# Attention's first group: scores from fp32 q in four row groups in place of split and stacked bf16

## The chip, the cores and the metric

One Trainium2 chip, all 8 cores. Each core runs the same program on its own 2 of 16 batches and shares nothing with the others. The metric is the device time of one launch, in microseconds, and it is that of the slowest core.

## The reference

An attention over 512 positions adds its result to x, and a GRU over 256 steps then adds its own. Only the attention is touched. Queries, keys and values are one and the same projection q; a key that the mask turns off gets -1e30, and a query that it turns off gets a row of equal weights.

```python
q = xt @ Wq.T                                    # 8 heads of 32
scores = scale * jnp.einsum('bhqd,bhkd->bhqk', qh, qh)
logits = (scores * cmask + (1.0 - cmask) * NEG) * rmask
attn = jax.nn.softmax(logits, axis=-1)
ctx = jnp.einsum('bhqk,bhkd->bhqd', attn, qh)
x = x + ctx_of_all_heads @ Wo.T                  # transposed back
x = x + gru(cond_2048, x, W_ih, W_hh, b_ih, b_hh)
```

## The kernel before

A core's attention is four groups, each of one batch and four heads of 32 columns (128 together). A group goes through three phases: it is projected and its q prepared; its row maxima are found by products that are thrown away (the "peeks"); and its scores are made, turned into exponentials and weighed. The engines work on neighbouring groups at a time. In a stage named after group G, TensorE makes the scores of G and, between the tiles, the peeks of G + 1, by a list of places (PEEKS), while group G + 2 is projected. Two stages ahead of the first have no scores to make: in the first, groups 0 and 1 are projected; in the second, group 0's peeks run.

q is masked by VectorE (`mask`, L399, from the PSUM bank `small` and the broadcast mask columns) and then split into three bf16 parts, high, middle and low (`split`, L214 to L218, and GpSimd's L316 for the low one). SyncE copies the parts into stacks (`stack_first` and `stack_second`, L237): for each head, 128 rows that hold four pairs of parts, and 67 more that hold the rest, two rows for the maximum and one for the mask. A peek (L482) is one bf16 product over the first 128 rows, 128 keys by 512 queries. A tile of scores is that product (L495) and a second one over the 67 rows (L502) into the same bank. There are 16 peeks and 16 tiles in a group, four heads by four blocks of 128 keys. VectorE reduces each peek to a column of maxima (L407). TensorE turns the 16 columns (L490), VectorE splits them into two bf16 parts (L412, L414), and SyncE writes them into the second stack (`place_max`, L265). ScalarE makes the exponentials (L378), GpSimd sums them (L327), and TensorE weighs the values with them (L512), four heads in four column groups.

Ahead of group 0's scores TensorE multiplies zeros (`keep_busy`, L457, 128x512 bf16): 10 products at the start, 6 behind each of the first two projections, 14 behind them, one behind each of group 0's peeks, and 12 inside its first tile. Group 0's peeks use four PSUM banks, those of the other groups two; scores use two. SyncE issues its transfers in the order in which `_(sp)` lists them, each behind its waits: weights, x, mask columns, mask rows, identity, output weights, then the stacks of group 0, those of group 1, the maxima of group 0, the loads of the next batch, and so on.

Of the kernel before, what the change touches and what calls it, by code (L numbers as in the profile page):

```python
# [18 lines left out]
P = 128  # L19
# [3 lines left out]
T = 512  # L23
# [14 lines left out]

PEEKS = [0, 2, 2, 3, 5, 5, 7, 8, 10, 12, 13, 15, 16, 16, 16, 16, 16]
P_RING = 3  # L40
ADDS = (KT - 1) * HG
# [81 lines left out]
def attention(nc, ctx, io, xT, ident, pre):  # L123
# [57 lines left out]
    hi_made, rest_made, mid_made, lo_made = sem("hi_made"), sem("rest_made"), sem("mid_made"), sem("lo_made")  # L181
    stacked1, stacked2 = ([sem(f"stacked{n}_{i}") for i in range(2)] for n in (1, 2))
    v_turned, v_copied = sem("v_turned"), sem("v_copied")
    peek_done, peek_used = sem("peek_done"), sem("peek_used")
# [18 lines left out]
    def peek_bank(G, s):  # L203

        banks = peek + score if G.n == 0 else peek
        return banks[s % len(banks)], len(banks)

    def split(eng, G):

        eng.wait_ge(q_masked, G.n + 1)  # L210
        hi, mid = q_hi[G.side], q_mid[G.side]
        wait(eng, stacked2[G.side], STACKED2 * G.turn)
        wait(eng, stacked1[G.side], STACKED1 * G.turn)
        eng.tensor_copy(hi[:, :], q_live[:, :]).then_inc(hi_made, 1)  # L214
        eng.wait_ge(hi_made, G.n + 1)
        eng.tensor_tensor(q_live[:, :], q_live[:, :], hi[:, :], ALU.subtract).then_inc(rest_made, 1)
        eng.wait_ge(rest_made, G.n + 1)
        eng.tensor_copy(mid[:, :], q_live[:, :]).then_inc(mid_made, 1)  # L218

    @block.sync  # L220
    def _(sp):
# [10 lines left out]
        def stack(G, part, made, places, done):  # L232

            sp.wait_ge(made, G.n + 1)
# [12 lines left out]
        def stack_second(G):  # L247
# [8 lines left out]
            for buffers, row in ((keys2, dead), (qrys2, live)):  # L256
                sp.dma_start(buffers[G.third][MASK_AT:MASK_AT + 1, :, :],
                             row[G.batch:G.batch + 1, :].rearrange("o (h t) -> o h t", h=1)
                             .to_broadcast([1, HG, T])).then_inc(stacked2[G.side], 16)

        def place_max(G):

            for part, made, at in ((max_hi, maxhi_made, MAX_AT), (max_lo, maxlo_made, MAX_AT + 1)):
                sp.wait_ge(made, G.n + 1)
                sp.dma_start(qrys2[G.third][at:at + 1, :, :], part[:, :]).then_inc(max_in, 16)  # L265

        for G in stages:
# [4 lines left out]
            if projected.n == 0:  # L272
                sp.dma_start(wq[:, :, :], io["wq"].rearrange("(g p) n -> p g n", p=P)).then_inc(wq_in, 16)
                load_x(projected)
                load_mask(projected)
                sp.dma_start(mask_rows, io["mask"]).then_inc(mrow_in, 16)
                sp.dma_start(ident[:, :], io["ident"]).then_inc(const_in, 16)
                sp.dma_start(wo[:, :, :], io["wo"].rearrange("(g p) n -> p g n", p=P)).then_inc(const_in, 16)
            if projected.exists:
                stack_first(projected)  # L280
                if after.n != 0:
                    stack_second(projected)
            if after.exists:
                place_max(after)
# [12 lines left out]
    def _(pool):  # L297
        for buffer in keys2:

            pool.memset(buffer[MAX_AT:MAX_AT + DK, :, :], -1.0).then_inc(keys2_set, 1)  # L300
        pool.wait_ge(keys2_set, len(keys2))
        pool.memset(ones[:, :], 1.0).then_inc(ones_made, 1)

        for G in stages:
# [3 lines left out]
            if projected.n == 1:  # L308
                split(pool, projected)
            if projected.exists:  # L310
                pool.wait_ge(mid_made, projected.n + 1)
                side = projected.side
                if projected.n > 1:
                    pool.wait_ge(stacked1[side], STACKED1 * projected.turn)
                    pool.wait_ge(stacked2[side], STACKED2 * projected.turn)
                pool.tensor_tensor(q_lo[side][:, :], q_live[:, :], q_mid[side][:, :], ALU.subtract).then_inc(lo_made, 1)  # L316
# [22 lines left out]
    def _(act):  # L339
# [21 lines left out]
        for G in stages:  # L361
# [5 lines left out]
            for i in range(KT):  # L367
                for h in range(HG):
                    if G.exists:
                        act.wait_ge(score_done, TILES * G.n + HG * i + h + 1)  # L370
                        if h == 0:

                            wait(act, round_done, KT * G.n + i - P_RING + 1)
                            if i >= P_RING:
                                act.wait_ge(added, ADDS * G.n + READ_BY[i - P_RING])
                            elif before.exists:
                                act.wait_ge(added, ADDS * before.n + READ_BY[i - P_RING + KT])
                        act.activation(probs[:, place(G, i), h, :], score[h % 2][:, :], ACT.Exp,  # L378
                                       scale=SCALE).then_inc(probs_made, 1)
# [12 lines left out]
    def _(dve):  # L392
        dve.memset(idle[:, :], 0.0).then_inc(idle_set, 1)

        def mask(G):
            dve.wait_ge(q_done, G.n + 1)
            dve.wait_ge(mask_in, 16 * (G.batch + 1))
            wait(dve, lo_made, G.n)
            dve.tensor_tensor(q_live[:, :], small[:, :], mask_cols[:, :], ALU.mult).then_inc(q_masked, 1)  # L399

# [28 lines left out]
        for G in stages:  # L429
            before, after, projected = G.shift(-1), G.shift(1), G.shift(2)  # L430
            if projected.n == 0:
                mask(projected)
                split(dve, projected)

                dve.wait_ge(mrow_in, 16)
                dve.tensor_copy(live[:, :], mask_rows).then_inc(live_made, 1)
                dve.tensor_scalar(mask_rows, mask_rows, -1.0, None, ALU.add).then_inc(dead_made, 1)
                dve.wait_ge(dead_made, 1)
                dve.tensor_scalar(dead[:, :], mask_rows, BIG, None, ALU.mult).then_inc(dead_made, 1)
                mask(projected.shift(1))  # L440
            else:
                for i in range(KT):
# [11 lines left out]
    def _(pe):  # L454
# [4 lines left out]
        def project(G):  # L459
            wait(pe, v_copied, G.n)  # L460
            wait(pe, maxlo_made, G.n - 1)
            for k in range(NG):
                pe.wait_ge(x_in[k], 16 * (G.batch + 1))
                mm = pe.matmul(small[:, :], wq[:, k, P * G.half:P * G.half + P], x_proj[:, k, :],
                               start=(k == 0), stop=(k == NG - 1))
# [8 lines left out]
        def peeks(G, first, last):  # L474

            if first == 0 and last > 0:
                pe.wait_ge(stacked1[G.side], STACKED1 * (G.turn + 1))
            for s in range(first, last):
                i, h = s // HG, s % HG
                bank, banks = peek_bank(G, s)  # L480
                wait(pe, peek_used, TILES * G.n + s + 1 - banks)
                pe.matmul(bank[:, :], keys1[G.third][:, h, times(i)], qrys1[G.third][:, h, :],  # L482
                          start=True, stop=True).then_inc(peek_done, 1)
                if G.n == 0:
                    keep_busy(1)

        def turn_max(G):
            pe.wait_ge(peek_used, TILES * (G.n + 1))
            pe.wait_ge(v_copied, min(G.n + 2, GROUPS))
            pe.transpose(small[0:HG * KT, 0:P], row_max[:, :], ident[:, :]).then_inc(max_turned, 1)  # L490

        def score_tile(G, i, h):

            wait(pe, probs_made, TILES * G.n + HG * i + h - 1)
            pe.matmul(score[h % 2][:, :], keys1[G.third][:, h, times(i)], qrys1[G.third][:, h, :],  # L495
                      start=True, stop=False)
            if i == 0 and h == 0:
                if G.n == 0:
                    keep_busy(12)
                pe.wait_ge(max_in, PLACED * (G.n + 1))  # L500
# [4 lines left out]
        def weigh(G, i):  # L505
# [5 lines left out]
            for h in range(HG):  # L511
                mm = pe.matmul(pv[DK * h:DK * h + DK, :], vals[G.third][:, i, h:P:HG], probs[:, place(G, i), h, :],  # L512
                               start=(i == 0), stop=(i == KT - 1))
# [48 lines left out]
        for G in stages:  # L562
            before, after, projected, done = G.shift(-1), G.shift(1), G.shift(2), G.shift(-2)
            if projected.n == 0:
                for early in (projected, projected.shift(1)):
                    project(early)
                    keep_busy(6)
                    if early.n == 0:
                        pe.wait_ge(const_in, 32)
                    turn_values(early)  # L570
                keep_busy(14)
                continue
            if G.n == GROUPS:
                break
            for i in range(KT):
                for h in range(HG):
                    if G.exists:
                        score_tile(G, i, h)
                    if after.exists:
                        peeks(after, PEEKS[HG * i + h], PEEKS[HG * i + h + 1])  # L580
# [8 lines left out]
                if i >= 1 and G.exists:  # L589
                    weigh(G, i - 1)  # L590
                if i == 2 and after.exists:
                    turn_max(after)
# [493 lines left out]
```

## Time and profile before

| | |
|---|---|
| median of three runs | 909.75 us (908.95 to 910.24) |
| the profiled execution | 911.0 us |
| its span, on its slowest core (3) | 909.1 us |
| spans of the other cores | 904.0 to 907.8 us |
| TensorE, VectorE, ScalarE, GpSimd busy | 95%, 56%, 49%, 21% |
| mean granted TensorE clock, by core | 0.995 to 0.998 of 2.4 GHz |

The attention takes the first 120 us or so of the span and the GRU the rest. All times below are microseconds from the start of core 3's span. A busy TensorE isn't a TensorE at its peak, because products overlap and their ends are modelled. An fp32 product shows as two records, each with its own load of weights.

### The profile page before, as it was taken

The page shows a single profiled execution, that of the slowest core. Times are in us where ns is not written, and L with a number is a line of the kernel's source. Part 1 is how long each engine was busy: PE and PEld are TensorE (multiplying, and loading weights), DVE is VectorE, ACT ScalarE, POOL GpSimd, SP SyncE. Part 2 cuts the span into 40 slices and gives each one's busy share as a digit, 9 for nine tenths or more (in the row PEclk, how much of TensorE's full clock was granted, in tenths as well). Part 3 has the DMA queues.
Part 4 walks back from the last instruction along what each step waited for, and adds up shares of the span by engine and source line. Part 5 has one row for each costly group of instructions (what it writes and reads, how often), then busy time and mean ns, then how long its engine had stood idle before and what let it go on. Part 6 is the DMA issues. An engine that isn't in the chain of part 4 may idle for free.

```text
span 909.1 us, 58572 instructions; the slowest of 8 cores (904.0 to 909.1 us)
## 1 busy us (share of the span) xinstructions
PE 861.6 (95%) x26140; PEld 675.7 (74%) x26140; DVE 510.8 (56%) x2672; ACT 447.5 (49%) x2439; POOL 195.2 (21%) x612
## 2 busy tenths in 40 slices
PE   7898989999999999999999999999999999999997
PEld 3222368888888888878888888888888878787776
DVE  3767437555555555555555555555555555555554
ACT  1254545545454555554555555545455555545453
POOL 6276821111111111111111121111111211111111
PEclk9999999999999999999999999999999999999999
DMA  7785200000000000000000000000000000000000
GB/s 138 129 188 154 97 25 9 9 4 14 5 13 5 14 5 13 16 13 5 13 4 14 4 6 13 16 14 4 14 4 13 5 14 16 13 4 13 5 5 14
DMA packets 13919, 24.20 MB, mean 27 GB/s; under 512 B 1858, under 2 KB 10722, under 8 KB 13668
## 3 DMA queue, kind: packets, MB, share of 16 engines
q1 hardware_dynamic: 13668, 20.46, 9.9%
q8 instruction: 205, 3.36, 1.5%
q14 instruction: 46, 0.38, 0.1%
HBM read 9.91 MB, written 1.05 MB: 12 GB/s over the span
## 4 chain that ended last, share of the span: by engine, by line
PE 67%; DVE 12%; ACT 5%; issue 2%; ACTq 0%
PE zn_sums L976 33%; PE r_sums L976 29%; DVE turned L894 4%; DVE n_pairs L899 4%; ACT z_triples L856 3%; PE gi_sum L951 3%; DVE states L913 3%; ACT h_triples L859 2%; PE gi_sum L957 1%; DVE turned_z L901 1%; PE y_turned L969 0%; ACT L840 0%; ACT y_rows L834 0%; DVE y L737 0%; ACT r_sums L825 0%
## 5 line engine op out<-in xcount | busy, mean ns | idle before, releaser
L976 PE MATMUL zn_sums<-whh,states 128*2 128x128 f32 x16384 | 545.1, 273 | 0.2
L976 PEld LDWEIGHTS zn_sums<-whh,states 128*2 128x2 f32 x16384 | 411.8, 85 | 38.6 <-issue 1.0
L976 PE MATMUL r_sums<-whh,states 128*2 128x128 f32 x8192 | 319.3, 273 | 27.5 <-DVE states L913 25.9
L976 PEld LDWEIGHTS r_sums<-whh,states 128*2 128x2 f32 x8192 | 194.3, 85 | 101.0 <-DVE states L913 91.8
L784 POOL COPY h_triples<-states 128x4 f32<-128x4 f32 x512 | 97.0, 190 | 652.3 <-DVE states L913 652.3
L894 DVE STREAM_TRANSPOSE turned<-r_sums 128x64 f32<-128x64 f32 x256 | 67.9, 265 | 249.0 <-PE r_sums L976 249.0
L851 ACT ACTIVATE turned<-turned 128x4 f32<-128x4 f32 x256 | 41.0, 160 | 276.2 <-DVE turned L894 276.2
L856 ACT ACTIVATE z_triples<-turned_z 128x4 f32<-128x4 f32 x512 | 107.2, 209 | 101.5 <-DVE turned_z L901 101.5
L899 DVE STREAM_TRANSPOSE n_pairs<-zn_sums 128x64 f32<-128x64 f32 x512 | 155.5, 304 | 2.0 <-PE zn_sums L976 1.8
L913 DVE TENSOR_TENSOR_SCAN states<-z_triples,h_triples 128x12 f32<-128x12 f32 x512 | 94.0, 184 | 89.7 <-ACT h_triples L859 63.0
L901 DVE STREAM_TRANSPOSE turned_z<-zn_sums 128x64 f32<-128x64 f32 x512 | 106.4, 208 | 0.0
L907 DVE TENSOR_TENSOR_SCAN turned<-turned,n_pairs 128x8 f32<-128x8 f32 x512 | 92.9, 181 | 0.1
L859 ACT ACTIVATE h_triples<-turned 128x8 f32<-128x8 f32 x512 | 91.6, 179 | 0.0
L828 ACT ACTIVATE zn_sums<-odd_seeds 128x128 f32<-128x128 f32 x256 | 69.3, 271 | 0.0
L828 ACT ACTIVATE zn_sums<-even_seeds 128x128 f32<-128x128 f32 x254 | 68.7, 271 | 0.0
L378 ACT ACTIVATE probs<-score 128x512 f32<-128x512 f32 x64 | 36.7, 598 | 57.8 <-PE score L502 57.7
L894 DVE STREAM_TRANSPOSE late_turned_r<-r_sums 128x64 f32<-128x64 f32 x256 | 59.5, 232 | 0.0
L407 DVE TENSOR_REDUCE row_max<-peek 128x1 f32<-128x512 f32 x56 | 35.6, 685 | 21.3 <-PE peek L482 21.2
L851 ACT ACTIVATE turned<-late_turned_r 128x4 f32<-128x4 f32 x256 | 45.6, 178 | 0.0
L951 PE MATMUL gi_sum<-wih,xT 128*32 128x256 f32 x512 | 39.2, 379 | 0.0
L825 ACT ACTIVATE r_sums<-odd_seeds 128x128 f32<-128x128 f32 x128 | 35.1, 274 | 0.0
L327 POOL TENSOR_TENSOR total<-total,probs 128x512 f32<-128x512 f32 x28 | 35.0, 1285 | 0.3 <-ACT probs L378 0.3
(91 smaller groups left out, 419.4 us busy)
## 6 DMA issues: line engine op xcount, KB each, us to landing
wih<-in_wih SPq DMA_DIRECT2D x4, 768.0 KB, 7.4
whh<-in_whh SPq DMA_DIRECT2D x4, 768.0 KB, 7.3
keys<-q_hi SPq DMA_DIRECT2D x12, 128.0 KB, 4.1
qrys<-q_hi SPq DMA_DIRECT2D x12, 128.0 KB, 4.3
even_seeds<-seed_rows SPq DMA_DIRECT2D x16, 96.0 KB
odd_seeds<-seed_rows SPq DMA_DIRECT2D x16, 96.0 KB
x_proj<-in_x SPq DMA_DIRECT2D x4, 256.0 KB, 3.8
keys<-q_mid SPq DMA_DIRECT2D x8, 128.0 KB, 4.5
```

The source lines that it names most:

```text
L784: pool.tensor_copy(h_triples[p][:, :, :, 1], states[:, t, p, :, :, 2]).then_inc(triples_made[p], 1)
L828: act.activation(zn_sums[p][:, 0:PAIR], seeds_of(t)[:, PAIR * (p + 1):PAIR * (p + 2)], ACT.Copy).then_inc(zn_seeded[p], 1)
L851: act.activation(r_pairs[p].rearrange("p (b c i) -> p b c i", b=B, i=2)[:, :, :, 1], turned_r[p][:, 0:B, :], ACT.Sigmoid).then_inc(pairs_m ...
L856: act.activation(z_triples[p][:, :, :, 2], turned_z[p][:, 0:B, :], ACT.Sigmoid)
L859: act.activation(h_triples[p][:, :, :, 0:3:2].rearrange("p b c i -> p (b c) i"), n_pre[p].rearrange("p (m i) -> p m i", i=2)[:, :, 1:2].to ...
L894: return dve.transpose(turned_r[p][:, :, :].rearrange("p o c -> p c o"), r_sums[t % 2][:, GATE * p:GATE * (p + 1)]).then_inc(r_turned[p], 1)
L899: dve.transpose(n_pairs[p][:, t:t + DK // B, :, :, 0].rearrange("p s b c -> p c (s b)"), zn_sums[p][:, GATE:PAIR]).then_inc(pairs_made[p], 1)
L901: dve.transpose(turned_z[p][:, :, :].rearrange("p o c -> p c o"), zn_sums[p][:, 0:GATE]).then_inc(z_turned[p], 1)
L907: dve.tensor_tensor_scan(n_pre[p], r_pairs[p], flat(n_pairs[p][:, t, :, :, :]), 0.0, ALU.mult, ALU.add).then_inc(npre_made[p], 1)
L913: dve.tensor_tensor_scan(flat(states[:, t + 1, p, :, :, :]), flat(z_triples[p]), flat(h_triples[p]), 0.0, ALU.mult, ALU.add).then_inc(stat ...
L951: mm = pe.matmul(gi_sum[i % 2][DK * j:DK * j + DK, 0:2 * PAIR], xT[:, f, BLOCK * n:BLOCK * n + BLOCK, :].rearrange("p s b -> p (s b)"), wi ...
L976: mm = pe.matmul(bank[DK * j:DK * j + B, 0:PAIR], states[:, t, k // PC, :, k % PC, 2], whh[:, k, j, at:at + PAIR], start=False, stop=(k == ...
```

## The change

Group 0 alone is treated in another way; groups 1 to 3 keep their splits and stacks.

- q of group 0 is masked into `q_first`, fp32, and stays there (in the buffer of `inv_sum`). Its columns are ordered head by head, by a weight of its own, `wq_first` (half the size of wq, kept in `total`), which is loaded ahead of x; the whole wq is now loaded behind the mask rows, ahead of the identity.
- A peek of group 0 is an fp32 product over the 32 rows of its head, with `q_first` as both operands. The four heads lie on four groups of 32 rows.
- A tile of its scores is that product and a bf16 one over three rows per head (two of the maximum, one of the mask) from `last_keys` and `last_qrys`. Its scores use four banks.
- The mask rows are prepared by GpSimd in place of VectorE, and SyncE places eight rows of them (`mask_first`) where group 0's stacks were; the maxima go out in two transfers as before.
- The peeks of group 0 are moved up: TensorE runs them between the two projections and the turned values of groups 0 and 1, and VectorE takes six maxima ahead of group 1's mask and ten behind it. The zero products between them are gone; 12 remain, behind the turned maxima.

```diff
+AHEAD = HG + 2
-        self.side, self.turn = n % 2, n // 2
+        self.side, self.turn = (n - 1) % 2, (n - 1) // 2
+    last_keys = sb("last_keys", [P, T], BF16)
+    last_qrys = sb("last_qrys", [P, T], BF16)
+    wq_first = total[:, 0, 0:NG * P].rearrange("p (g n) -> p g n", g=NG)
+    q_first = inv_sum
+    def score_bank(G, h):
+        return (score + [psum_p, final])[h] if G.n == 0 else score[h % 2]
+    def head(h):
+        return slice(DK * h, DK * h + DK)
...  SyncE
+        def mask_first():
+            sp.wait_ge(last_set, 1)
+            sp.wait_ge(dead_made, 2)
+            sp.wait_ge(live_made, 1)
+            for rows, row in ((last_keys, dead), (last_qrys, live)):
+                for h in range(HG):
+                    sp.dma_start(rows[DK * h + 2:DK * h + 3, :], row[0:1, :]).then_inc(last_in, 16)
+        def place_first_max():
+            for part, made, at in ((max_hi, maxhi_made, 0), (max_lo, maxlo_made, 1)):
+                sp.wait_ge(made, 1)
+                sp.dma_start(last_qrys[at:P:DK, :], part[:, :]).then_inc(max_in, 16)
-                sp.dma_start(wq[:, :, :], io["wq"].rearrange("(g p) n -> p g n", p=P)).then_inc(wq_in, 16)
+                sp.dma_start(wq_first, io["wq_first"].rearrange("(g p) n -> p g n", p=P)).then_inc(wq_in, 16)
                 load_x(projected)
                 load_mask(projected)
                 sp.dma_start(mask_rows, io["mask"]).then_inc(mrow_in, 16)
+                sp.dma_start(wq[:, :, :], io["wq"].rearrange("(g p) n -> p g n", p=P)).then_inc(wq_in, 16)
-            if projected.exists:
+            if projected.n == 0:
+                mask_first()
+            elif projected.exists:
                 stack_first(projected)
-            if after.exists:
+            if after.n == 0:
+                place_first_max()
+            elif after.exists:
                 place_max(after)
...  GpSimd
+        pool.memset(last_keys[:, :], -1.0).then_inc(last_set, 1)
+        pool.wait_ge(mrow_in, 16)
+        pool.tensor_copy(live[:, :], mask_rows).then_inc(live_made, 1)
+        pool.tensor_scalar(mask_rows, mask_rows, -1.0, None, ALU.add).then_inc(dead_made, 1)
+        pool.wait_ge(dead_made, 1)
+        pool.tensor_scalar(dead[:, :], mask_rows, BIG, None, ALU.mult).then_inc(dead_made, 1)
...  VectorE
-                split(dve, projected)
-                dve.wait_ge(mrow_in, 16)
...
+                maxima(projected, 0, AHEAD)
                 mask(projected.shift(1))
+            elif after.n == 0:
+                maxima(after, AHEAD, TILES)
...  TensorE, peeks
-                pe.matmul(bank[:, :], keys1[G.third][:, h, times(i)], qrys1[G.third][:, h, :],
-                          start=True, stop=True).then_inc(peek_done, 1)
                 if G.n == 0:
-                    keep_busy(1)
+                    keys, qrys = q_first[head(h), times(i)], q_first[head(h), :]
+                else:
+                    keys, qrys = keys1[G.third][:, h, times(i)], qrys1[G.third][:, h, :]
+                pe.matmul(bank[:, :], keys, qrys, start=True, stop=True).then_inc(peek_done, 1)
+        def first_scores(i, h):
+            wait(pe, probs_made, HG * (i - 1) + h + 1)
+            bank = score_bank(Group(0), h)
+            pe.matmul(bank[:, :], q_first[head(h), times(i)], q_first[head(h), :], start=True, stop=False)
+            if i == 0 and h == 0:
+                pe.wait_ge(last_in, 16 * 2 * HG)
+                pe.wait_ge(max_in, PLACED)
+            pe.matmul(bank[:, :], last_keys[DK * h:DK * h + 3, times(i)], last_qrys[DK * h:DK * h + 3, :],
+                      start=False, stop=True).then_inc(score_done, 1)
...  weigh
+                of_head = head(h) if G.n == 0 else slice(h, P, HG)
...  the first stages
-                for early in (projected, projected.shift(1)):
-                    project(early)
-                    keep_busy(6)
-                    if early.n == 0:
-                        pe.wait_ge(const_in, 32)
-                    turn_values(early)
-                keep_busy(14)
+                later = projected.shift(1)
+                project(projected)
+                peeks(projected, 0, HG)
+                pe.wait_ge(const_in, 32)
+                turn_values(projected)
+                peeks(projected, HG, AHEAD)
+                pe.wait_ge(wq_in, 32)
+                project(later)
+                peeks(projected, AHEAD, AHEAD + 2)
+                turn_values(later)
+                peeks(projected, AHEAD + 2, TILES)
+                turn_max(projected)
+                keep_busy(12)
                 continue
...  the inputs
+        "wq_first": np.asarray(L0_cond_Wq).T[:, 0:P],
```

## Rows read from the trace of the kernel before

**Rows 1.** The page, part 1: busy time, share of the span, instructions by engine

```profile
PE 861.6 (95%) x26140; PEld 675.7 (74%) x26140; DVE 510.8 (56%) x2672; ACT 447.5 (49%) x2439; POOL 195.2 (21%) x612
```

**Rows 2.** Chain of waits, 100 to 140 us: start, length, what

```profile
123.11 1.77 PE gi_sum L951 x32
```

**Rows 3.** Timeline to 45 us: start, length, engine, line, operation, output, inputs, count, [idle before]

```profile
3.54 0.43 SPq L278 DMA_DIRECT2D wo<-in_wo  x1
...
8.66 0.69 DVE L399 TENSOR_TENSOR q_live<-small,mask_cols 128x512 f32<-128x512 f32 x1 [7.53 <-DMA mask_cols<-in_mask]
...
9.84 0.69 SPq L237 DMA_DIRECT2D keys<-q_hi  x1
...
10.13 0.63 PE L471 MATMUL small<-ident,q_all 128*128 128x128 f32 x4 [0.99 <-ACT q_all L343]
...
10.79 0.60 ACT L348 ACTIVATE vals<-small 128x512 f32<-128x512 f32 x1 [0.81 <-PE small L471]
...
11.44 1.98 PE L464 MATMUL small<-x_proj,wq 128*128 128x512 f32 x4 [0.69 <-ACT vals L348]
...
13.46 0.69 DVE L399 TENSOR_TENSOR q_live<-small,mask_cols 128x512 f32<-128x512 f32 x1 [0.40 <-PE small L464]
...
19.44 0.39 PE L482 MATMUL peek<-qrys,keys 128*128 128x512 bf16 x1 [0.92 <-DMA keys<-q_lo]
...
19.86 1.29 DVE L407 TENSOR_REDUCE row_max<-peek 128x1 f32<-128x512 f32 x2 [5.71 <-PE peek L482]
...
28.25 1.28 DVE L407 TENSOR_REDUCE row_max<-score 128x1 f32<-128x512 f32 x2
...
29.58 0.28 PE L490 MATMUL small<-ident,row_max 128*16 128x128 f32 x1 [1.78 <-DVE row_max L407]
...
32.59 0.39 PE L502 MATMUL score<-qrys,keys 67*128 67x512 bf16 x1
```

**Rows 4.** Windows: us, busy PE, PEld, DVE, ACT, POOL (count), clock, DMA share, GB/s

```profile
2.00:4.00 2.00, 2.00 (x6) 0.76 (x5) 0.00 (x0) 0.02 (x1) 2.00 (x2) 1.00 0.88 270
...
26.00:28.00 2.00, 1.80 (x7) 0.33 (x6) 2.00 (x4) 0.00 (x0) 0.00 (x0) 1.00 1.12 143
```

**Rows 5.** Timeline, weight loads of one projection's second and third record

```profile
11.98 0.19 PEld L464 LDWEIGHTS small<-x_proj,wq 128*128 128x128 f32 x1 [0.24 <-issue]
...
12.41 0.19 PEld L464 LDWEIGHTS small<-x_proj,wq 128*128 128x128 f32 x1 [0.24 <-issue]
```

**Rows 6.** Timeline around one weighing; windows of its line alone: PE, PEld (in flight)

```profile
49.67 1.09 PE L512 MATMUL pv<-probs,vals 128*32 128x512 f32 x8
...
50.70 0.28 PE L490 MATMUL small<-ident,row_max 128*16 128x128 f32 x1
...
49.70:49.80 0.10, 0.10 (x4) 0.10 (x8) 1.00 1.21 164
...
50.10:50.20 0.10, 0.10 (x8) 0.00 (x0) 1.00 1.11 164
```

**Rows 7.** List of DMA issues: count, KB each, us from issue to landing

```profile
wo<-in_wo SPq DMA_DIRECT2D x1, 256.0 KB, 5.9
```

**Rows 8.** Timeline, GpSimd: split of the second group's q

```profile
14.22 0.61 POOL L214 CAST q_hi<-q_live 128x512 bf16<-128x512 f32 x1 [1.88 <-DVE q_live L399]
...
16.82 1.15 POOL L316 TENSOR_TENSOR q_lo<-q_live,q_mid 128x512 bf16<-128x512 f32 x1
```

**Rows 9.** Timeline, stage of the first group's scores

```profile
38.76 0.69 DVE L399 TENSOR_TENSOR q_live<-small,mask_cols 128x512 f32<-128x512 f32 x1 [2.06 <-issue]
...
41.75 0.61 PE L482 MATMUL peek<-qrys,keys 128*128 128x512 bf16 x1 [2.62 <-DVE row_max L407]
...
54.16 0.39 PE L495 MATMUL score<-qrys,keys 128*128 128x512 bf16 x1
```

**Rows 10.** Windows, columns as in group 4

```profile
42.00:44.00 2.00, 2.00 (x6) 0.77 (x5) 1.30 (x3) 0.60 (x1) 2.00 (x3) 0.50 1.01 169
```

**Rows 11.** Timeline, ScalarE: two exponentials

```profile
52.74 1.09 ACT L378 ACTIVATE probs<-score 128x512 f32<-128x512 f32 x2 [0.21 <-PE score L502]
```

More of the change, by code:

```diff
@@ L232, in stack @@
         def stack(G, part, made, places, done):
-            sp.wait_ge(made, G.n + 1)
+            sp.wait_ge(made, G.n)
             for buffers, quarter in places:
@@ L309, in _ @@
                 split(pool, projected)
-            if projected.exists:
-                pool.wait_ge(mid_made, projected.n + 1)
+            if projected.exists and projected.n > 0:
+                pool.wait_ge(mid_made, projected.n)
                 side = projected.side
-                if projected.n > 1:
-                    pool.wait_ge(stacked1[side], STACKED1 * projected.turn)
-                    pool.wait_ge(stacked2[side], STACKED2 * projected.turn)
+                wait(pool, stacked1[side], STACKED1 * projected.turn)
+                wait(pool, stacked2[side], STACKED2 * projected.turn)
                 pool.tensor_tensor(q_lo[side][:, :], q_live[:, :], q_mid[side][:, :], ALU.subtract).then_inc(lo_made, 1)
@@ L397, in mask @@
             dve.wait_ge(mask_in, 16 * (G.batch + 1))
-            wait(dve, lo_made, G.n)
-            dve.tensor_tensor(q_live[:, :], small[:, :], mask_cols[:, :], ALU.mult).then_inc(q_masked, 1)
+            wait(dve, lo_made, G.n - 1)
+            out = q_first if G.n == 0 else q_live
+            dve.tensor_tensor(out[:, :], small[:, :], mask_cols[:, :], ALU.mult).then_inc(q_masked, 1)
         def maxima(G, first, last):
@@ L463, in project @@
                 pe.wait_ge(x_in[k], 16 * (G.batch + 1))
-                mm = pe.matmul(small[:, :], wq[:, k, P * G.half:P * G.half + P], x_proj[:, k, :],
+                weights = wq_first[:, k, :] if G.n == 0 else wq[:, k, P * G.half:P * G.half + P]
+                mm = pe.matmul(small[:, :], weights, x_proj[:, k, :],
                                start=(k == 0), stop=(k == NG - 1))
@@ L476, in peeks @@
             if first == 0 and last > 0:
-                pe.wait_ge(stacked1[G.side], STACKED1 * (G.turn + 1))
+                if G.n == 0:
+                    pe.wait_ge(q_masked, 1)
+                else:
+                    pe.wait_ge(stacked1[G.side], STACKED1 * (G.turn + 1))
             for s in range(first, last):
@@ L497, in score_tile @@
             if i == 0 and h == 0:
-                if G.n == 0:
-                    keep_busy(12)
                 pe.wait_ge(max_in, PLACED * (G.n + 1))
@@ L511, in weigh @@
             for h in range(HG):
-                mm = pe.matmul(pv[DK * h:DK * h + DK, :], vals[G.third][:, i, h:P:HG], probs[:, place(G, i), h, :],
+                of_head = head(h) if G.n == 0 else slice(h, P, HG)
+                mm = pe.matmul(pv[DK * h:DK * h + DK, :], vals[G.third][:, i, of_head], probs[:, place(G, i), h, :],
                                start=(i == 0), stop=(i == KT - 1))
@@ L578, in _ @@
                         score_tile(G, i, h)
-                    if after.exists:
+                    if after.exists and after.n > 0:
                         peeks(after, PEEKS[HG * i + h], PEEKS[HG * i + h + 1])
@@ L590, in _ @@
                     weigh(G, i - 1)
-                if i == 2 and after.exists:
+                if i == 2 and after.exists and after.n > 0:
                     turn_max(after)
```

15 lines of the change are left out of this document (8 added, 7 removed).

## The prediction

> **What bounds the kernel now.** I read the page first, for what fills the span: TensorE is busy for 95% of it [rows 1], and nearly all of that is the recurrence. The chain of waits shows where the recurrence begins: its first product, of the inputs with their weights, runs at 123.11 us [rows 2], and from there one step follows the other to the end. The diff touches nothing behind that point, so what the attention saves or loses ahead of 123 us is what the whole program saves or loses. The profiled execution took 911.0 us, 909.1 of it span on core 3; it lies 1.25 us over the median of 909.75, so I take differences from its trace and set them against the median.
>
> The timeline of the first 33 us comes next. The first q is masked at 8.66, when the mask columns land. Then SyncE issues the stacks from 9.84, and the first peek can only start at 19.44, behind the last of eight. Sixteen maxima follow on VectorE in pairs, from 19.86 to 29.53 (28.25 and 1.28): 9.67 us, 0.605 each. The maxima are turned at 29.58, and the first tile of scores closes at 32.59 [rows 3]. So ten of these 33 us are spent moving split copies of q, and VectorE paces the next ten.
>
> **The start of the first group, after.** I go along the new order, engine by engine.
>
> The first mask stays at 8.66. It waits for the mask columns, whose queue now has the small first weight ahead of it: 128 KB in place of 256, but in as many packets of half the size. 2 KB packets moved at 270 GB/s and 1 KB packets at 143 [rows 4], so a packet of either size costs about the same, and I estimate no gain; at most 128 KB at 270 GB/s, 0.5 us.
>
> Masked q is there at 9.35 (8.66 and 0.69) and four peeks start at 9.4. An fp32 product over 512 columns is two records, 0.43 us apart [rows 5], so 0.86 us of streaming; a bf16 one is a single pass, half a record, 0.215. No matmul in this trace uses row groups. The nearest rows are the column groups of the weighing: eight records, four heads, in 1.09 us, with four running at first and all eight in flight when the second halves begin [rows 6]. Four heads side by side cost what one costs. I take the same for four row groups, because banks and rows differ per head just as columns did; the other bound is one after the other, 3.44 us. The first four maxima are then there at 10.5, and VectorE works from 10.5 to 12.95.
>
> The Trainium skill, in "TensorE: Matmul & The Clock Gate", Part 3, gives four row tiles of 512 columns a measured speedup of 3.07; no run here shows it. By that the four peeks would take 1.12 us (an estimate), which would not move what follows.
>
> TensorE next waits for identity and output weights. The latter landed 5.9 us after their issue at 3.54 [rows 3, 7], that is at 9.44; a whole 256 KB now goes ahead of them, 1.85 us at 143 GB/s [rows 4], so 11.3 to 11.7. Turning the values takes 0.63, ScalarE copies them in 0.6, and the second group's projection (1.98, all [rows 3]) ends at 14.75, against 13.42 now. Its mask starts at 14.8 in place of 13.46 [rows 3]. Peeks 4 and 5 sit in front of the projection and their maxima end at 14.2, so VectorE is free for it. It costs the second group 1.35 us.
>
> The ten remaining maxima: 6 and 7 run until 16.75. The turned values of the second group wait for ScalarE's copy of q and end at 16.85, so peeks 8 and on give their first result at 17.8, and eight maxima at 0.605 end at 22.65. VectorE stays the pace, since one bank is refilled every 2.4 us and an fp32 peek needs about 1.1. Turning the maxima to the landed low half took 3.01 us (29.58 to 32.59 [rows 3]); here 22.7 and 3.0 give 25.7.
>
> Three others end nearly as late. TensorE has 12 fillers (2.6 us) and the first half of the first tile (0.86) behind the turned maxima: 26.4. SyncE waits for VectorE's old mask rows, now made on GpSimd: a copy of 0.61 and two operations that I bound by 0.61 and 1.15 [rows 8], from about 9 on (their load stands behind the columns'), so done at 10.8 to 12. Eight one-row transfers follow, each up to 0.69 to issue like the first stack [rows 3], until 16 to 17.5. The second group's split runs on GpSimd as before, 1.35 later: its first third at 16.2, its last at 19.3 (17.97 and 1.35 [rows 8]). So the stack of the second group, and the maxima queued behind it on SyncE, is held by nothing but those eight issues: first issue near 16.6, and eight stacks took 9.6 us from the first issue to the peek now (9.84 to 19.44 [rows 3]), so 26.2, at worst 27.1. That wait stands behind the first tile on TensorE, where the second group's peeks follow. I take 26.4 for the close of the first tile, against 32.59: **6.2 us gained**, between 5.5 and 7.
>
> **The scores of the first group, after.** Now the stage lasts from 32.59 to the next group's first tile at 54.16, 21.57 us [rows 3, 9]. It is not full: the third group's mask waits for its columns until 38.76, and TensorE then stands 2.62 us behind VectorE at 41.75 [rows 9]; behind that the clock was granted at 0.50, 1.2 GHz, from 42 to 44 us [rows 10]. Its own work is 16 tiles of two bf16 products (6.9), 16 peeks (3.4), a projection (1.7), values (0.5) and three weighings (2.6): 15 us.
>
> After, a tile is 0.86 and 0.215. The peeks of the second group, on all rows, stand between the tiles: by the list of places the 16 tiles fall into 11 runs (3, 3, 4 and 1 in the four rounds), and within a run I let the heads overlap. Eleven runs of 1.075 are 11.8. Each change between row groups and the whole array costs a drain: from the weighing's last stream (49.67 and 0.86) to the next product at 50.70 are 0.17 us [rows 6], which I take 22 times, 3.7. The sum is 11.8 + 3.4 + 1.7 + 0.5 + 2.6 + 3.7 = 23.7, less 0.9 for the half tile that ran before the start, and 1.6 at the end, as the next group's first tile waits for the fifteenth of the exponentials, 0.545 each on ScalarE [rows 11], of which the last four now come together. That gives 24.4: **2.9 us lost**. The waits for the mask columns (their load is issued behind the maxima, so it moves with them) and for VectorE lie inside these drains and streams now. Without drains the stage would be bound by VectorE as it is now, a loss of about 0; with the heads serial inside a run it would be 3.5 more (next part).
>
> "TensorEngine Tiling (Array Packing)", Key Properties, in the Trainium skill also says that changing the tiling mode drains TensorE; the 0.17 us of [rows 6] agrees.
>
> Taken at nothing: the contiguous value columns (their loads hide under streams), the later groups (the same orders, all shifted), the GRU's weights (issued in step with the attention and far ahead of 123 us). Sum: 6.2 - 2.9 = 3.3 us gained, 907.7 for the profiled execution, **906.5** against the median.
>
> **The rivals.** (1) *Row groups don't overlap.* Peeks then come every 0.86 and TensorE paces them: the ten after the second projection end at 26.7, the first tile closes at 30.4 (gain 2.2); the stage pays 16 tiles instead of 11 runs, 5.4 more, a loss of 8.3. Net 6 slower: 916. It decides when four peeks take over 2.4 us. Against it: the column groups of [rows 6]. For it: no row here has row groups.
> (2) *A short product blocks its neighbour.* If TensorE starts in order, the three-row product must wait for its own head's fp32 one, and the next head's waits behind it; a run of n tiles costs 0.86 n. That adds 0.86 for each of two pairs and 2.6 for the last run, 4.3, of which ScalarE's pace hides some: 3.5. Net 0.2 slower, 910. The records of [rows 6] speak against it: the second half of one head did not hold the first half of the next. "TensorE: Matmul & The Clock Gate", Part 3, in the Trainium skill states that matmuls start and end strictly in order. By that rule, with the two halves issued head by head, the trace does not agree.
> (3) *Drains are cheap or hidden.* Net 6.2 faster: 903.5. The stage's idle 6 us now speak for it.
> (4) *The clock falls where fillers are gone.* The fillers between the peeks and behind the projections are removed; the stall of 2.62 us in [rows 9] preceded 1.2 GHz [rows 10], and the new start has idle stretches of 1 to 2 us. Projections, values and runs at half speed add 2 to 3: net 1 faster, 908.8.
>
> **How the numbers follow.** Forecast 45% (906.5, own range 905 to 908.2), (1) 15%, (2) 15%, (3) 15%, (4) 10%. The range 902.5 to 911.5 leaves out (1) and the far end of (3). A measurement tells about 0.2%, 1.8 us, from no change: faster is (3) and most of the forecast with a little of (4), 58%; same is (2), the rest of (4) and the forecast's edge, 22%; slower is (1) and the bad end of (2), 20%.
>
> **What would show it.** Right: four peeks within 1.2 us from 9.4, the last maximum near 22.7, the first tile closed near 26.4, the next group's near 51, the first product of the recurrence near 119.8. Wrong: peeks 0.86 apart (1); in the last round, tiles 0.86 apart (2); no gap around the peeks in the stage (3); 0.50 in the clock ahead of 26 us (4). A first tile far behind the turned maxima would mean that SyncE's eight small transfers or the stacks hold it.

## The result: 914.35 us, slower than before

The changed kernel takes 914.35 us, the median of nine runs (910.62 to 916.45), against 909.67 for the kernel before in nine (908.01 to 910.25). The ratio is 1.0054, 95% interval 1.0037 to 1.007: slower by about half a per cent, where 906.5 was forecast. In some executions two or more cores have a lower granted clock in the recurrence; the comparisons leave those executions out, and in e5's profile the spans of cores 6 and 7, where it happened, are not read.

The page of the profiled execution (914.35 us; slowest core 2, span 912.6 us), part 1 and the clock line of part 2:

```profile
PE 868.1 (95%) x26122; PEld 677.3 (74%) x26130; DVE 506.7 (56%) x2666; ACT 445.7 (49%) x2439; POOL 198.8 (22%) x615
...
PEclk8879999999999999999999999999999999999999
```

TensorE's share is that of [rows 1]. What is new stands in the first slices: the granted clock is below full in the first three. The timeline of core 2 (start, length, engine, line, operation, output, inputs, count) has the steps of the forecast:

```profile
9.61 0.70 PE L527 MATMUL peek<-inv_sum 32*128 32x512 f32 x2 [2.56 <-DVE inv_sum L440]
...
9.63 0.70 PE L527 MATMUL score<-inv_sum 32*128 32x512 f32 x2
...
10.69 0.87 PE L509 MATMUL small<-ident,q_all 128*128 128x128 f32 x4
10.77 1.29 DVE L448 TENSOR_REDUCE row_max<-peek 128x1 f32<-128x512 f32 x2 [1.21 <-PE score L527]
...
14.12 3.78 PE L502 MATMUL small<-x_proj,wq 128*128 128x512 f32 x4
...
25.99 0.38 PE L532 MATMUL small<-ident,row_max 128*16 128x128 f32 x1 [1.27 <-DVE row_max L448]
...
26.59 3.62 PE L494 MATMUL final<-idle 128*128 128x512 bf16 x8 [0.22 <-issue]
...
32.39 0.38 PE L542 MATMUL score<-last_qrys,last_keys 3*128 3x512 bf16 x1
...
33.23 0.69 PE L538 MATMUL score<-inv_sum 32*128 32x512 f32 x1
33.24 0.69 PE L538 MATMUL psum_p<-inv_sum 32*128 32x512 f32 x1
...
34.19 0.38 PE L542 MATMUL score<-last_qrys,last_keys 3*128 3x512 bf16 x1
34.20 0.38 PE L542 MATMUL psum_p<-last_qrys,last_keys 3*128 3x512 bf16 x1
34.51 0.39 PE L527 MATMUL peek<-qrys,keys 128*128 128x512 bf16 x1
...
61.03 0.38 PE L556 MATMUL score<-qrys,keys 67*128 67x512 bf16 x1
```

Peeks start at 9.61 and not at 19.44 [rows 3], and the first maximum follows at 10.77, as planned. But the second projection takes 3.78 us instead of 1.98 [rows 3], and eight of the twelve zero products behind the turned maxima take 3.62. The first tile closes at 32.39, only 0.2 us ahead of the 32.59 of [rows 3], and the next group's first tile at 61.03 (L556, the second product). The windows of the same core (us, busy time of PE, PEld, DVE, ACT, POOL with counts, granted clock, DMA share, GB/s) say why:

```profile
14.00:16.00 2.00, 2.00 (x4) 0.85 (x4) 0.91 (x2) 0.00 (x0) 0.00 (x0) 0.50 0.02 2
...
28.00:30.00 2.00, 2.00 (x6) 0.62 (x5) 0.00 (x0) 0.00 (x0) 0.00 (x0) 0.50 0.42 95
...
50.00:52.00 2.00, 2.00 (x5) 0.40 (x4) 0.59 (x1) 0.60 (x1) 0.59 (x2) 0.50 0.66 80
52.00:54.00 2.00, 2.00 (x3) 0.37 (x3) 0.69 (x2) 0.00 (x0) 0.80 (x1) 0.50 0.00 0
```

All four stretches run at 0.50, 1.2 GHz, and TensorE is busy through all of them. Core 3 of the same execution shows the plan nearly undisturbed at first:

```profile
12.65 1.98 PE L502 MATMUL small<-x_proj,wq 128*128 128x512 f32 x4
...
22.96 0.38 PE L532 MATMUL small<-ident,row_max 128*16 128x128 f32 x1 [0.79 <-DVE row_max L448]
...
28.91 0.38 PE L542 MATMUL score<-last_qrys,last_keys 3*128 3x512 bf16 x1
...
54.26 0.38 PE L556 MATMUL score<-qrys,keys 67*128 67x512 bf16 x1
```

To compare cores and kernels I take three stretches of each: up to the first tile's close (the head), from there to the close of the next group's first tile (the stage), and the rest of the attention. The mean granted clock of a window gives the time spent at 1.2 GHz ("low clock"), twice the missing share times its length; the clock is given in hundredths, so this is good to about 0.3 us. For the stage of cores 2 and 3:

```profile
32.39:61.03 28.64, 27.82 (x97) 7.76 (x96) 13.11 (x22) 9.78 (x18) 12.28 (x10) 0.82 0.54 81
...
28.91:54.26 25.35, 24.69 (x98) 7.24 (x97) 13.11 (x22) 9.79 (x18) 12.30 (x10) 0.93 0.58 89
```

Core 2 has 2 x 0.18 x 28.64 = 10.3 us of low clock in 28.64, core 3 has 3.5 in 25.35. In the same way, by core of the profiled executions:

| | before | changed |
|---|---|---|
| first tile closed | 32.5 to 34.4 | 27.9 to 29.1, core 2 32.4 |
| low clock from 9 us to it | 0 to 3.4 us | 3.4 to 7.0, core 2 13.6 |
| stage, by its low clock | 19.5 (0), 21 to 21.8 (3.5), 23.1 and 23.4 (7) | 25.4 (3.5), 26.3 and 26.6 (6.8), 28.6 (10.3, five cores) |
| recurrence begins | 119.8 to 122.9 | 120.3 to 125.1, core 2 127.1 |

On cores 0, 1 and 3 the recurrence begins at 120.3 to 121.3, early in the range of before; on the other five it begins at 123.7 to 127.1, and the slowest core is the metric.

### The profile page after: what moved, and what is told of

Its sections match the earlier page's. It is cut to its first block, busy times and chain, and to the rows that moved or that the text cites. A ratio compares the mean times of both kernels' runs of the same rounds, so it can differ in the third digit from the quotient of the medians.

```text
span 912.6 us, 58533 instructions; the slowest of 8 cores (905.1 to 912.6 us)
## 1 busy us (share of the span) xinstructions
PE 868.1 (95%) x26122; PEld 677.3 (74%) x26130; DVE 506.7 (56%) x2666; ACT 445.7 (49%) x2439; POOL 198.8 (22%) x615
## 4 chain that ended last, share of the span: by engine, by line
PE 67%; DVE 12%; ACT 5%; issue 2%; ACTq 0%
PE zn_sums L1037 33%; PE r_sums L1037 29%; DVE turned L955 4%; DVE n_pairs L960 4%; ACT z_triples L917 3%; PE gi_sum L1012 3%; DVE states L974 3%; ACT h_triples L920 2%; PE gi_sum L1018 1%; DVE turned_z L962 1%; PE y_turned L1030 0%; ACT L901 0%; ACT y_rows L895 0%; DVE y L798 0%; ACT r_sums L886 0%
## 5 line engine op out<-in xcount | busy, mean ns | idle before, releaser
L418 ACT ACTIVATE probs<-score 128x512 f32<-128x512 f32 x56 | 32.1, 597 | 51.9 <-PE score L556 27.3
```

## Experiments

Theory A: the row groups do what was forecast for them, and what the forecast lacks is TensorE's clock. It falls twice on every core: in the head, where the zero products between the peeks are gone, and in the stage, where single tiles on 32 of 128 rows follow one another and TensorE has hardly any idle time (27.82 of 28.64 us busy on core 2). Its rivals: the falls have nothing to do with the rows (idle stretches, fp32 products, or the many changes between row groups and the whole array), or the clock has no part in the loss and the stage is simply too long.

### e1: zero products back in the head

```diff
                 project(projected)
+                keep_busy(6)
                 peeks(projected, 0, HG)
...
-                peeks(projected, AHEAD + 2, TILES)
+                for s in range(AHEAD + 2, TILES, 2):
+                    peeks(projected, s, s + 2)
+                    keep_busy(1)
                 turn_max(projected)
```

> The changed kernel with zero products put back ahead of the first group's scores only: 6 behind the first projection and one behind each pair of the last eight peeks. Theory A (the clock at 1.2 GHz is what the forecast lacked, and in the head it falls because the zero products between the peeks are gone): no low clock from 9 to 28 us on most cores, the turned maxima at 23 to 23.5 (pairs and a zero product cost up to 0.85 us), the first tile closed near 26.5 to 27 instead of 28 to 32, and the slowest core 1.5 to 3 us faster than the changed kernel, 911 to 913; the fall in the stage of the scores (44 to 54 us) stays. Rival (all falls come from the idle stretches of the head): the fall in the stage goes too, and the time is 906 to 907. Rival (the clock has no part in it): first tile and total as in the changed kernel, 914.

911.05 us, the median of nine runs (before on this chip 908.25; ratio 1.0048, 1.002 to 1.0075). Windows of its slowest core, head and stage:

```profile
9.00:27.40 18.40, 16.67 (x66) 5.86 (x64) 11.77 (x20) 2.39 (x4) 11.86 (x9) 1.00 0.46 76
27.40:57.62 30.22, 29.56 (x98) 8.29 (x96) 13.11 (x22) 9.78 (x18) 12.28 (x10) 0.77 0.63 98
```

The head is at full clock and the tile closes at 27.40, 3.76 us behind the turned maxima (23.64); on five of eight cores there is no low clock in it, on the other three 3.5 us. The stage keeps its falls on every core, 6.9 to 13.9 us, so the rival that blames idle stretches for all of them is out, and the gain in the head is partly lost again behind it.

### e2 and e10: four heads side by side in the stage

```diff
-                    if after.exists and after.n > 0:
+                    if after.exists and after.n > 1:
                         peeks(after, PEEKS[HG * i + h], PEEKS[HG * i + h + 1])
...
+                first, last = (PEEKS[HG * i], PEEKS[HG * i + HG]) if after.n == 1 else (0, 0)
+                split_at = last if i == 0 else min(first + 2, last)
+                peeks(after, first, split_at)
                 if i == 0 and projected.exists and projected.n > 1:
                     project(projected)
...
                     weigh(G, i - 1)
+                peeks(after, split_at, last)
                 if i == 2 and after.exists and after.n > 0:
                     turn_max(after)
```

> The changed kernel with the second group's peeks of the first scoring stage moved out from between the four heads' tiles: each round makes its four tiles side by side (4 runs instead of 11), then two peeks, then the projection, turned values or weighing, then the other peeks. Theory A (single tiles on 32 of 128 rows cost 1.38 us of TensorE each and leave three quarters of the rows still, behind which the clock falls without any idle time): the stage from the first tile's close to the next group's first tile shrinks from 25 to 28 us to 18.5 to 20, the low clock in it shortens or goes, and the slowest core is at 906 to 909. Rival (the stage is paced by VectorE's mask and maxima): it stays near 24, total 912 or more.

> The kernel of e2 (bunched peeks, no zero products in the head) again, since too few runs of e2 were left for an interval. Theory A: 3 to 6 us faster than the kernel before, some 1 to 3 us behind the 901.55 of e3, and with more spread, since the head still falls to 1.2 GHz for 3.4 to 13.5 us per core.

e2 took 904.22 us. e10 took 902.66 to 907.76 in the five runs compared; the ratio to before is 0.9968 (0.995 to 0.9985). Core 7 of e2:

```profile
9.00:27.54 18.54, 16.38 (x65) 6.22 (x61) 11.09 (x19) 1.84 (x4) 10.61 (x9) 0.91 0.49 91
27.54:47.68 20.14, 15.21 (x94) 4.40 (x87) 12.73 (x22) 9.04 (x18) 12.13 (x10) 1.00 0.75 119
```

The stage is 20.1 us on all eight cores, at full clock on all, in both runs. The head still falls, for 3.3 to 13.5 us. So order alone takes the falls out of the stage and makes the change a small gain. It does so with more idle time in the stage, not less: TensorE is busy for 15.21 of 20.14 us.

### e3: both edits, a version that beats both kernels

> Both edits together. Theory A: the gains add, no low clock ahead of 28 us, little behind; 903 to 906, below the kernel before. Rival (the falls come at random and any order has them): 909 to 912.

901.55 us (901.47 to 902.13) against 908.25: ratio 0.9927, 0.9912 to 0.9942. Core 3's timeline, and the stage of core 2 in a window:

```profile
27.30 0.37 PE L542 MATMUL score<-last_qrys,last_keys 3*128 3x512 bf16 x1
...
33.07 0.70 PE L538 MATMUL score<-inv_sum 32*128 32x512 f32 x2
33.09 0.69 PE L538 MATMUL psum_p<-inv_sum 32*128 32x512 f32 x1
33.10 0.69 PE L538 MATMUL final<-inv_sum 32*128 32x512 f32 x1
...
48.39 0.38 PE L556 MATMUL score<-qrys,keys 67*128 67x512 bf16 x1
```

```profile
27.30:49.19 21.89, 15.33 (x96) 4.42 (x87) 12.64 (x22) 9.35 (x18) 12.45 (x11) 1.00 0.84 151
```

Seven of eight cores close the first tile at 26.8 to 27.8 with no low clock ahead of it, one at 29.25; the stage has none on any core. Four heads start within 0.03 us of each other. The recurrence begins at 113.5 to 116.1, on the slowest core 6.9 us sooner than before. That is better than Theory A's own 903 to 906.

### e4: all 128 rows, nothing else moved

```diff
-                    keys, qrys = q_first[head(h), times(i)], q_first[head(h), :]
+                    keys, qrys = q_first[:, times(i)], q_first[:, :]
...
-            pe.matmul(bank[:, :], q_first[head(h), times(i)], q_first[head(h), :], start=True, stop=False)
+            pe.matmul(bank[:, :], q_first[:, times(i)], q_first[:, :], start=True, stop=False)
```

> The changed kernel with each peek and each tile's fp32 product of the first group taken over all 128 rows of q instead of the 32 of its head (so the heads are not told apart in the first group's scores). Nothing overlaps then: peeks 0.86 us apart, each tile of scores 1.28 with its changes of mode, stage near 29 us. Theory A (the clock falls because only a quarter of the rows works while TensorE is busy): no low clock in the stage of the scores and none while the peeks run. Rival (the clock falls for another reason that lies in this stage, such as fp32 products, the changes of mode or what the other engines do): low clock from about 44 to 54 us as in the changed kernel, on all cores, and a stage of over 33 us.

The stage is 29.2 us on every core, and its clock is full on every core:

```profile
30.18:59.40 29.22, 29.22 (x98) 9.24 (x97) 13.29 (x22) 10.53 (x18) 15.36 (x13) 1.00 0.72 130
```

```profile
30.93 1.02 PE L538 MATMUL score<-inv_sum 128*128 128x512 f32 x2
31.89 0.39 PE L542 MATMUL score<-last_qrys,last_keys 3*128 3x512 bf16 x1
32.20 1.13 PE L538 MATMUL psum_p<-inv_sum 128*128 128x512 f32 x2
```

This stage has the same fp32 products, the same three-row products, no fewer changes of mode, and the same order; only the rows of the fp32 products differ. The clock does not fall in it. It also shows what the row groups are worth: without them a tile takes 1.27 us from the one to the next (30.93 to 32.20) and the peeks end 3 to 6 us later on seven of the eight cores. In the head, two cores still had 3.3 us of low clock, six none; there the expectation held for most and not for all. That head has no zero products between its peeks either, as in the changed kernel, where every core had 3.4 us or more. So this kernel is slow for another reason, with 916.47 us.

### e7: a quarter of the rows in the kernel before

```diff
-                pe.matmul(bank[:, :], keys1[G.third][:, h, times(i)], qrys1[G.third][:, h, :],
+                pe.matmul(bank[:, :], keys1[G.third][0:DK, h, times(i)], qrys1[G.third][0:DK, h, :],
...
-            pe.matmul(score[h % 2][:, :], keys1[G.third][:, h, times(i)], qrys1[G.third][:, h, :],
+            pe.matmul(score[h % 2][:, :], keys1[G.third][0:DK, h, times(i)], qrys1[G.third][0:DK, h, :],
```

> The kernel before with the first product of every tile of scores and every peek, in all four groups, taken over 32 of the 128 rows of the stacks (three of the four pairs of parts are left out of it), at the same size, order and count. Theory A (rows at work set the clock while TensorE is busy): more and longer stretches of 1.2 GHz than the 3.4 to 6.8 us per core of the kernel before, in the later stages too (54 to 115 us), and a time 3 to 10 us longer. Rival (fp32 or the changes between row groups and the whole array bring the clock down): low clock as before, time within 2 us of it.

953.02 us against 908.42 (median of four): 44.6 longer, far beyond the expected 3 to 10. Windows of its slowest core, and of the kernel before in nearly the same places:

```profile
55.00:75.00 20.00, 20.00 (x52) 3.90 (x51) 5.28 (x10) 5.38 (x9) 6.27 (x6) 0.50 0.33 120
...
95.00:140.00 45.00, 45.00 (x122) 7.14 (x118) 15.40 (x21) 14.11 (x24) 16.89 (x15) 0.50 0.28 98
```

```profile
55.00:75.00 20.00, 19.28 (x98) 6.04 (x97) 16.12 (x23) 10.45 (x20) 15.44 (x13) 1.00 0.76 201
...
95.00:120.00 25.00, 24.24 (x146) 10.50 (x146) 10.67 (x8) 11.70 (x22) 16.70 (x17) 1.00 0.28 101
```

TensorE is busy through all of 95 to 140 and stays at 1.2 GHz; the same instructions on all rows ran at full clock. These are bf16 products with no fp32 among tiles and peeks. e7 alone doesn't rule out the changes of mode, as its 32-row products bring them into the kernel before; but e4 leaves them in and has no falls in its stage, and e7 leaves fp32 out and has them. What these falling stretches share is that TensorE works on few of its rows.

### e5: the kernel before without its zero products

```diff
                     project(early)
-                    keep_busy(6)
...
                     turn_values(early)
-                keep_busy(14)
...
-                if G.n == 0:
-                    keep_busy(1)
```

> The kernel before with the zero products behind the first two projections and between the first group's peeks taken out (the first 10 and the 12 inside the first tile stay); its peeks are bf16 over all 128 rows. Theory A (rows at work matter, but in the head the missing zero products matter as well): the clock falls to 1.2 GHz in the head, between 12 and 33 us, on most cores, for 3.4 us or more each, and the first tile closes 1 to 2 us later than 32.6; the stage of the scores is as before (19.5 us at full clock). Rival (in the changed kernel only the row groups bring the clock down, so the zero products were not needed): no more low clock ahead of 33 us than the 0 to 3.4 us of the kernel before, and the same time within 1 us.

Core 0, head and stage:

```profile
9.00:36.19 27.19, 19.05 (x42) 5.71 (x44) 15.17 (x26) 2.39 (x4) 10.08 (x7) 0.62 0.80 115
36.19:55.48 19.29, 17.21 (x81) 5.69 (x81) 12.74 (x22) 9.88 (x18) 12.03 (x10) 1.00 0.83 129
```

The clock falls in the head on all cores, 10 to 20 us of it, though the peeks are on all rows here: there TensorE waits for VectorE between them. So the zero products do hold the clock in the head, as Theory A has it. The time is the rival's: the maxima are turned at 29.2 to 30.5 (before 29.4 to 30.3), the tile closes at 32.8 to 36.2, the stage then runs at full clock on seven cores (19.3 to 19.6), the recurrence begins at 119.2 to 122.3, and the spans of cores 0 to 5 are 903.0 to 907.3 (the 925.92 us of the launch are those of cores 6 and 7). While VectorE set the pace, low clock cost next to nothing; behind the last maximum it cost up to 2.7 us (5.73 from the turned maxima to the close on core 0, 3.01 at full clock before), and on seven cores the stage without a fall gave that back.

### e8 and e9: zero products in the stage

```diff
             bank = score_bank(Group(0), h)
+            if h in ((0, 1, 3), (0, 2, 3), (0, 1, 2, 3), (0,))[i]:
+                for _ in range(1):
+                    pe.matmul(bank[:, :], idle[:, 0:P], idle[:, :], start=True, stop=True)
             pe.matmul(bank[:, :], q_first[head(h), times(i)], q_first[head(h), :], start=True, stop=False)
```

Both are on top of e1. In e9 the count is 3.

> The changed kernel with the zero products of e1 in the head, and one zero product over all 128 rows ahead of each of the 11 runs of tiles in the first scoring stage; the order of the stage, with its 11 runs, stays. It adds 11 times 0.215, 2.4 us, to a stage that lasts about 23.7 us at full clock (from the changed kernel's cores: 25.4 at 3.5 us of low clock, 28.6 at 10.3). Theory A (rows at work): the low clock in the stage gets shorter than the 7 to 14 us of e1. If it goes altogether, the stage is 26.1 on all cores. Rival (the clock falls from the order of the stage, its many changes of mode): as much low clock as in e1, stage 28 to 32.

> As e8 with three zero products ahead of each run, 7.1 us of work more. Theory A: no low clock in the stage and 30.8 us for it on all cores, so that holding the clock in this way costs more than the 1.7 to 4.9 us that its fall costs. Rival (changes of mode): 7 to 14 us of low clock, stage over 34.

```profile
27.23:53.34 26.11, 25.47 (x107) 7.66 (x106) 13.20 (x22) 9.80 (x18) 12.28 (x10) 1.00 0.60 106
```

```profile
28.75:59.18 30.43, 29.25 (x125) 9.54 (x127) 13.21 (x22) 9.79 (x18) 12.34 (x10) 1.00 0.58 94
```

With one zero product per run, two cores hold full clock and take 26.1 us, the rest have 3.3 to 13.6 us of low clock and up to 32.5 (5.1 on average over the cores, 9.7 in e1; one core has as much as the worst of e1); with three, all eight hold it and take 30.4, though every change of mode is still there. The expected numbers were 26.1 and 30.8. 26.1 less 11 x 0.215 is 23.7 us for the stage in its own order at full clock, the same as the changed kernel's own cores give (25.35 at 3.5 us of low clock, 28.6 at 10.3, so 0.48 us per us, and 23.7 at none). So of the 8.5 us that e2's order took from the 28.6 of five cores, 4.9 are the clock and 3.6 what the order saves at full clock. The times, 911.56 and 912.68, each of one run, are no better than e1's: zero products pay for the clock about what its fall costs, and e2's order holds it in the stage without them.

### e6: fewer zero products behind the turned maxima

```diff
-                keep_busy(12)
+                keep_busy(8)
```

(on top of e3)

> Both edits (zero products in the head, peeks bunched behind each round) with 8 in place of 12 zero products behind the turned maxima. If the path to the first tile is TensorE's own (12 zero products of 0.215, a drain and the first half tile of 0.97 end at 27.2), the tile closes 0.6 to 0.9 us sooner, at 26.3, where the maxima land, and the time is 900.7 to 901.2 against 901.55. If the maxima's transfers or the second group's stack hold it, or the clock falls in the gap, nothing or a loss: 901.5 to 904.

902.48 us, the median of three runs, ratio 0.9931 (0.9907 to 0.9955) to before, so no gain over e3. Six of its eight cores have low clock in the stage, as core 0:

```profile
27.89:51.61 23.72, 18.62 (x94) 5.64 (x97) 12.92 (x22) 9.14 (x18) 12.17 (x10) 0.86 0.77 122
```

The tile closes at 26.6 to 28.0, hardly sooner, and the stage takes up to 23.7 in place of 20.1 to 21.9. The second expectation held: on five cores, all of them among the six, the first tile waited 0.3 to 0.7 us for the low half of the maxima. This stage has the order of e3, so few rows are not the whole account of when the clock falls; what brought it down here isn't shown.

## Why the prediction was wrong

**The failing step is the clock.** The sum took full clock from 9 us to the end of the stage and has no term for its fall; rival (4), which had it fall, got 10% and a price of 2 to 3 us for the head and stage together. On the slowest core the two stretches took 10 more than forecast: the first tile closed at 32.4 instead of 26.4 (6.0), and the stage took 28.6, where the forecast, counted to the same row, has 24.6 (4.0; against the 23.7 at full clock the fall itself cost 4.9). Set against that are the forecast gain of 3.3 and 2.4 us behind the stage (from the close of the next group's first tile to the recurrence, core 3 of before took 68.5 and had a fall there, core 2 now took 66.1 and had none). So the recurrence should begin 6.0 + 4.0 - 3.3 - 2.4 = 4.3 later; it begins 4.2 later, at 127.1 in place of 122.9.

Two things were behind it. First, I priced the missing zero products by idle stretches of 1 to 2 us, because the one fall I had read stood behind an idle stretch of 2.62 [rows 9, 10]. e1 and e5 show that they mattered. On seven cores the low clock of the head cost next to nothing up to the last maximum, which VectorE paces; it cost 1.7 to 2.3 us behind it, where the 12 zero products and the first half tile took 5.4 to 6.1 us in place of the 3.76 of e1. On core 2 it also fell across the second projection, and the maxima were turned at 25.99 instead of 22.7: 3.3 of its 6.0 lie ahead of the last maximum. Second, and larger on most cores, the fall in the stage was no part of any rival. I read a busy TensorE as a safe one. The changed kernel's stage and e7 show it at 1.2 GHz with hardly any idle time while many of its products use 32 of the rows; e4's stage, and the kernel before from 95 to 120 us, show 2.4 GHz with the same products on all rows.

**The other steps held.** Four peeks in row groups cost about one: they start at 9.61, TensorE's next product at 10.69, 1.08 us later, and the first maximum at 10.77. "TensorE: Matmul & The Clock Gate", Part 3, of the Trainium skill gives such four a speedup of 3.07, an estimate of 1.12 us for them; the trace agrees, with 1.08. On core 3 the second projection ran from 12.65 to 14.63 (forecast end 14.75), and the maxima were turned at 22.5 to 23.0 on seven cores (forecast 22.7). In the changed kernel the wait for the eight mask rows, the maxima or the stacks never came last. The stage at full clock is 23.7, forecast 24.6. Within it the terms were a little off and cancelled: a drain is nearer 0.1 than 0.17 (34.20 and 0.215 to 34.51), and an fp32 half tile takes 0.96 rather than 0.86 (33.23 to 34.19). Against core 3 of before, whose 21.8 held 3.5 us of low clock [rows 10], the order alone would have lost 1.9, forecast 2.9; against a stage of before at full clock, 19.5, it loses 4.2.

**The rivals.** (1), row groups one after the other, is out (the four peeks; e4 is what it would have looked like, with a stage of 29.2). (2), the three-row product that blocks its neighbour, is out: 33.23 and 33.24 are the fp32 products of two heads, and 34.19 and 34.20 their three-row ones, although the first head's stands between the two in the program. The rule of "TensorE: Matmul & The Clock Gate", Part 3, of the Trainium skill, that matmuls start in strict order, does not agree with these rows. (3) is out with the stage at 23.7 or more. (4) came, three to five times as dear, and with a second cause that it did not have.

## What to carry to other kernels

A product on one of four row groups was as long here as one on all rows (an fp32 half tile took 0.96 us on either, 33.23 to 34.19 and, in e4, 30.93 to 31.89), and the array's time is won only when the four run side by side; put them next to each other and move other products out from between them. Before pricing a stretch, look not only for idle time of TensorE but for how much of the array it uses: stretches of single row groups ran partly at 1.2 GHz here, and a few zero products or a better order decided between a loss of 0.5% and a gain of 0.7%. On several cores the slowest counts, so a cost that only some cores have is paid in full.

## What the runs showed of the hardware that I had not expected

TensorE at 1.2 GHz while it is hardly idle: 45 of 45 us busy at 0.50 in e7, and 3.5 to 10.3 us of the changed kernel's stage, on every core. The same stage with its fp32 products on all 128 rows kept 2.4 GHz (e4, eight cores of eight). How few rows are too few no run here settles. And low clock need not cost: in e5 10 to 20 us of it ahead of the first tile left the start of the recurrence where it was.
